# Attention's second product with probability blocks as weights and results by tokens; turned rows added on TensorE in the convolution stage

## The diff under test

In `attend` the turned probabilities become the weights, in blocks of 128 x 128, and v the moving side (65 columns: hi, a column for the denominator, lo; 33 for whole blocks), so that results lie by tokens. ScalarE scales the probabilities by 2^14 while it writes `hi`, and VectorE's subtraction does the same for `lo`. VectorE keeps the negated score and its minimum; the minimum over three parts is taken after the next step's score. GpSimd joins hi and lo and multiplies by a reciprocal from VectorE; results are stored by tokens. The masks are loaded ahead of image 2 (the first ones ahead of image 1) instead of image 3. In `mix_and_normalise` the denominators' round trip, their loads and VectorE's join and scale go; TensorE turns the stored rows into the convolution's sums, with 11 taps instead of 12; VectorE starts its sum with one tap and the bias.

```diff
-VS = 3 * HD
+VS = 2 * HD + 1
-P_SHIFT = 14 * float(np.log(2.0))
+P_SCALE = float(1 << 14)
...
-                if b == 3:
+                if b == (1 if first else 2):
                     for t in range(TG):
...
                 u = (h * GI + g) * B + b
                 pool.wait_ge(evac_ok, u + 1)
...
+                pool.tensor_tensor(out_sum[:, :, :], out_sb[b % 2][:, :, 0:HD], out_sb[b % 2][:, :, HD + 1:], ALU.add)\
+                    .then_inc(joined, 1)
...
+                pool.tensor_tensor(att_sb[b % 2][:, :, :], out_sum[:, :, :],
+                                   over[b % 2][:, :, None].to_broadcast([P, TG, HD]), ALU.mult)\
+                    .then_inc(att_ok, 1)
...
+                pool.dma_start(att_v[b, g, h], att_sb[b % 2][:, :, :]).then_inc(stored[b % 2], 16)
...
             if aj in WHOLE:
-                last = pe.matmul(out_ps[:VS, :GT], v_whole[ab][:, WHOLE.index(aj), :],
-                                 whole[aj % PART_RING], start=(aj == 0), stop=(aj == JPU - 1))
+                for t in range(TG):
+                    last = pe.matmul(out_ps[:, t, 0:HD + 1], whole[aj % PART_RING][:, t * P:(t + 1) * P],
+                                     v_whole[ab][:, WHOLE.index(aj), :], start=False, stop=False,
+                                     skip_group_check=True)
             else:
                 for part in (hi, lo):
-                    last = pe.matmul(out_ps[:VS, :GT], v_sb[ab][:, aj, :], part[aj % PART_RING],
-                                     start=(aj == 0 and part is hi), stop=(aj == JPU - 1 and part is lo))
+                    for t in range(TG):
+                        last = pe.matmul(out_ps[:, t, :], part[aj % PART_RING][:, t * P:(t + 1) * P],
+                                         v_sb[ab][:, aj, 0:VS], start=(aj == 0 and part is hi and t == 0),
+                                         stop=(aj == JPU - 1 and part is lo and t == TG - 1), skip_group_check=True)
...
                             act.wait_ge(turn_done, JPI + it * JPI + j + 1)
-
-                            act.wait_ge(av_done, it * JPI + j + 1)
                             part = (whole if tj in WHOLE else hi)[tj % PART_RING]
-                            act.activation(part[:, :], turn_ps[tj % T_RING][:, :GT], ACT.Identity)\
+                            act.activation(part[:, :], turn_ps[tj % T_RING][:, :GT], ACT.Identity, scale=P_SCALE)\
                                 .then_inc(hi_ok, 1)
...
-                            act.activation(out_sb[ub % 2][:, :], out_ps[:VS, :GT], ACT.Identity).then_inc(evac_ok, 1)
+                            act.activation(out_sb[ub % 2][:, :, :], out_ps, ACT.Identity).then_inc(evac_ok, 1)
...
-                    if part == 2:
-
-                        dve.wait_ge(score_taken, 2 + it * SPI + k + 1)
-                        part_wait(dve, passed)
-                        dve.tensor_tensor_reduce(out=junk[:, :], in0=row_max[b % 2][:, t, :], in1=shift[:, :],
-                                                 scale=-1.0, scalar=3e38, op0=ALU.add, op1=ALU.min,
-                                                 accum_out=neg_max[b % 2][:, t:t + 1]).then_inc(max_ok, 1)
+                if c % 3 == 0 and not (static and not 0 < it * SPI + k <= ITER * SPI):
+
+                    rb, rt = (k - 1) // UC % B, (k - 1) % UC // 3
+                    dve.wait_ge(score_taken, 2 + it * SPI + k)
+                    part_wait(dve, passed)
+                    dve.tensor_reduce(neg_max[rb % 2][:, rt:rt + 1], row_max[rb % 2][:, rt, :], AX.X, ALU.min)\
+                        .then_inc(max_ok, 1)
...
-                        dve.tensor_tensor(lo[tj % PART_RING][:, :], turn_ps[tj % T_RING][:, :GT],
-                                          hi[tj % PART_RING][:, :], ALU.subtract).then_inc(lo_ok, 1)
+                        dve.scalar_tensor_tensor(out=lo[tj % PART_RING][:, :], in0=turn_ps[tj % T_RING][:, :GT],
+                                                 scalar=P_SCALE, in1=hi[tj % PART_RING][:, :], op0=ALU.mult,
+                                                 op1=ALU.subtract).then_inc(lo_ok, 1)
+                    if j % JPU == OVER_AT and not (static and not JPU <= it * JPI + j < (ITER + 1) * JPI):
...
+                        dve.reciprocal(over[u % 2][:, :], out_sb[u % 2][:, :, HD]).then_inc(over_ok, 1)
...
-            sp.dma_start(denom[:, :], scr["att_sum"].rearrange("h (q n) -> (h q) n", q=P // NH)).then_inc(denom_in, 16)
-            sp.wait_ge(denom_ok, 1)
-            sp.dma_start(scr["denom"].rearrange("h (q n) -> (h q) n", q=P // NH), denom[:, :]).then_inc(denom_in, 16)
-            sp.wait_ge(denom_in, 32)
...
+                    for t in range(TG):
+                        last = pe.matmul(conv_ps[m][:, t * P:(t + 1) * P], att[par][:, t, m * P:(m + 1) * P],
+                                         ident[:, :], start=False, stop=(t == TG - 1), skip_group_check=True)
...
-                step(dve.tensor_tensor(att[par][:, 0, :, :], att[par][:, 0, :, :], att[par][:, 1, :, :], ALU.add))
-                step(dve.scalar_tensor_tensor(out=acc[:, :, :], in0=att[par][:, 0, :, :], scalar=1.0 / V_SCALE,
-                                              in1=att[par][:, 2, :, :], op0=ALU.mult, op1=ALU.mult))
-                add_taps(par, DVE_TAPS[:EARLY])
...
+                    step.mark(dve.tensor_scalar(acc[:, m, :], win[par][:, m, q // 5 * W:q // 5 * W + GT],
+                                                taps[:, m, q:q + 1], dw_b[:, m:m + 1], ALU.mult, ALU.add))
```

More of the change, by code:

```diff
@@ L146, in project_and_pack @@
     scr["v_rows"] = nc.dram_tensor("scr_v_rows", (M, C), F32, kind="Internal").ap()
+    scr["att_rows"] = nc.dram_tensor("scr_att_rows", (M, C), F32, kind="Internal").ap()
     ctx = ExitStack()
@@ L431, in attend @@
         k_sb = [s.sb(f"k{b}", [P, N], F16) for b in range(B)]
-        v_sb = [s.sb(f"v{b}", [P, JM, VS], F16) for b in range(B)]
+        v_sb = [s.sb(f"v{b}", [P, JM, VS + 1], F16) for b in range(B)]
         mask = [s.sb(f"mask{t}", [P, N]) for t in range(TG)]
@@ L436, in attend @@
         neg_max = [s.sb(f"neg_max{i}", [P, TG]) for i in range(2)]
-        shift = s.sb("shift", [P, 3])
-        junk = s.sb("junk", [P, 3])
         pair = [s.sb(f"pair{i}", [P, 2 * GT], F16) for i in range(PART_RING)]
@@ L443, in attend @@
         v_rows = [s.sb(f"v_rows{b}", [P, JM, HD]) for b in range(B)]
-        v_whole = [s.sb(f"v_whole{b}", [P, len(WHOLE), VS]) for b in range(B)]
-        out_sb = [s.sb(f"out{i}", [VS, GT]) for i in range(2)]
+        v_whole = [s.sb(f"v_whole{b}", [P, len(WHOLE), HD + 1]) for b in range(B)]
+        out_sb = [s.sb(f"out{i}", [P, TG, VS]) for i in range(2)]
+        over = [s.sb(f"over{i}", [P, TG]) for i in range(2)]
+        out_sum = s.sb("out_sum", [P, TG, HD])
+        att_sb = [s.sb(f"att{i}", [P, TG, HD]) for i in range(2)]
         ident = s.sb("ident", [P, P])
@@ L448, in attend @@
         turn_ps = [s.ps(f"turn{i}", [P, 512]) for i in range(T_RING)]
-        out_ps = s.ps("out_ps", [P, 512])
+        out_bank = s.ps("out_ps", [P, 512])
+        out_ps = out_bank[:, 0:TG * VS].rearrange("p (t v) -> p t v", v=VS)
         ident_ok = s.sem("ident_ok")
@@ L467, in attend @@
         evac_ok = s.sem("evac_ok")
+        joined = s.sem("joined")
+        over_ok = s.sem("over_ok")
+        att_ok = s.sem("att_ok")
         stored = [s.sem(f"stored{i}") for i in range(2)]
-        shift_ok = s.sem("shift_ok")
         passed = s.sem("passed")
+        OVER_AT = 6
         def splits(j):
@@ L544, in _ @@
             for b in range(B):
-                pool.memset(v_whole[b][:, :, HD:2 * HD], 0.0)
-                pool.memset(v_whole[b][:, :, 2 * HD:], 1.0)
+                pool.memset(v_whole[b][:, :, HD:], V_SCALE)
+                pool.memset(v_sb[b][:, :, HD:HD + 1], V_SCALE)
+            att_v = scr["att_rows"].rearrange("(b g t p) (h d) -> b g h p t d", b=B, t=TG, p=P, d=HD)
             def unit(h, g, b):
@@ L550, in unit @@
                 pool.wait_ge(evac_ok, u + 1)
[L551 to L556, removed]
+                part_wait(pool, passed)
+                pool.tensor_tensor(out_sum[:, :, :], out_sb[b % 2][:, :, 0:HD], out_sb[b % 2][:, :, HD + 1:], ALU.add)\
+                    .then_inc(joined, 1)
+                pool.wait_ge(stored[b % 2], 16 * ((h * GI + g) * (B // 2) + b // 2))
+                part_wait(pool, passed)
+                pool.wait_ge(joined, u + 1)
+                part_wait(pool, passed)
+                pool.wait_ge(over_ok, u + 1)
+                part_wait(pool, passed)
+                pool.tensor_tensor(att_sb[b % 2][:, :, :], out_sum[:, :, :],
+                                   over[b % 2][:, :, None].to_broadcast([P, TG, HD]), ALU.mult)\
+                    .then_inc(att_ok, 1)
+                pool.wait_ge(att_ok, u + 1)
+                part_wait(pool, passed)
+                pool.dma_start(att_v[b, g, h], att_sb[b % 2][:, :, :]).then_inc(stored[b % 2], 16)
             def parts_of_v(h, b):
```

(82 more changed lines are left out.)

## The program it belongs to

```python
attn = jnp.einsum('bhnd,bhmd->bhnm', qr, kr) + mask          # N = 2304 tokens, mask by head
out = jnp.einsum('bhnm,bhmd->bhnd', jax.nn.softmax(attn, axis=-1), vr)
out = out.transpose(0, 2, 1, 3).reshape(B, H, W, C)
out = out + lepe                                              # 5x5 depthwise convolution of v, + dw_b
x = x + (out @ Wo + bo)
t = _to_tokens(x)
t = t + _L0_ffn_ref(_ln_t(t), ...)
```

## Baseline

| | |
|---|---|
| time, median of 3 runs (lowest to highest) | 6197.18 us (6195.55 to 6207.1) |
| profiled execution: time, span | 6216.25 us, 6214.7 us |
| busy over the span | PE 88%, DVE 83%, ACT 56%, POOL 18% |
| 2000 to 3000 us (all attention), busy | PE 932.70, DVE 884.07, ACT 867.62 us; granted clock 0.98 |
| 4000 to 4200 us (all `mix_and_normalise`), busy | DVE 186.64, PE 179.17, ACT 9.36 us; granted clock 0.94 |
| constants' first load of `mix_and_normalise`, its first convolution | at 3845.25 us, at 3872.59 us |
| the subtraction for `lo` (L726), 128x384 | 551 ns, 2880 times |
| ScalarE's write of a turned block (L681), its exponential (L671) | 487 ns, 3456 times; 931 ns, 1728 times |

### Its profile

One profiled execution on the slowest core, in us unless ns is written; L12 is line 12 of the kernel. 1 busy time (PEld: TensorE's weight loads), 2 busy tenths in 40 slices (PEclk: granted clock), 3 DMA queues, 4 the chain that ended last, 5 costly groups with the idle time before them and its releaser, 6 DMA issues. The chain is left out here.

```text
span 6214.7 us, 111532 instructions
## 1 busy us (share of the span) xinstructions
PE 5446.0 (88%) x31140; PEld 4065.7 (65%) x31140; DVE 5129.5 (83%) x10720; ACT 3450.6 (56%) x6440; POOL 1125.3 (18%) x1323
## 2 busy tenths in 40 slices
PE   8978999999999999999999997888789999778780
PEld 5645767667766677677776775555478887555570
DVE  5748989889988899899888997999769884777758
ACT  4537888888888888888888885000022222111110
POOL 0001010010110110100101101311100002788810
PEclk9988999999999999999999998999889999888895
DMA  4333122222122221221222112443421112111119
GB/s 126 117 113 90 58 73 70 76 72 67 66 80 73 73 66 66 88 66 63 68 88 71 59 59 63 125 123 115 115 93 47 47 49 102 19 21 19 21 54 344
DMA packets 361677, 498.34 MB, mean 80 GB/s; under 512 B 147912, under 2 KB 282616, under 8 KB 342040
## 3 DMA queue, kind: packets, MB, share of 16 engines
q1 hardware_dynamic: 286840, 405.73, 20.4%
q0 software_dynamic: 38592, 50.29, 3.7%
q10 hardware_dynamic: 35808, 37.59, 1.7%
HBM read 359.84 MB, written 133.64 MB: 79 GB/s over the span
## 5 line engine op out<-in xcount | busy, mean ns | idle before, releaser
L635 PE MATMUL att_turn<-att_ident,att_prob 128*128 128x128 f32 x10368 | 1740.0, 277 | 181.9 <-DVE att_pair L726 170.7
L635 PEld LDWEIGHTS att_turn<-att_ident,att_prob 128*128 128x128 f32 x10368 | 1272.7, 142 | 762.7 <-DVE att_pair L726 441.0
L681 ACT ACTIVATE att_pair<-att_turn 128x384 f16<-128x384 f32 (+1 forms) x3456 | 1598.0, 487 | 299.6 <-PE att_turn L635 178.0
L710 DVE CUSTOM_DVE_ANT_0 att_prob<-att_score,att_mask 128x768 f32<-128x768 f32 x1728 | 1638.6, 948 | 139.8 <-DMA att_mask<-in_mask 120.8
L671 ACT ACTIVATE att_prob<-att_prob,att_neg_max 128x768 f32<-128x768 f32 x1728 | 1607.5, 931 | 176.4 <-issue 119.2
L726 DVE TENSOR_TENSOR att_pair<-att_turn,att_pair 128x384 f16<-128x384 f32 x2880 | 1497.8, 551 | 172.0 <-ACT att_pair L681 170.6
L605 PE MATMUL att_out_ps<-att_pair,att_v 128*96 128x384 f16 x5760 | 1390.8, 329 | 3.4 <-POOL att_v L571 3.4
L622 PE MATMUL att_score<-att_k,att_q 128*128 128x512 f16 (+1 forms) x3456 | 860.0, 331 | 87.2 <-DVE att_row_max L710 38.5
L1430 ACT ACTIVATE gat_hidden<-gat_h_ps,gat_b 128x256 f32<-128x256 f32 x576 | 241.6, 471 | 992.2 <-PE gat_h_ps L1487 992.2
L553 POOL DMA_DIRECT2D scr_att<-att_out x384 | 194.8, 507 | 2873.5 <-ACT att_out L689 2859.4
L605 PEld LDWEIGHTS att_out_ps<-att_pair,att_v 128*96 128x96 f16 x5760 | 678.5, 124 | 20.1 <-POOL att_v L571 3.6
(11 more groups left out here) (231 smaller groups left out, 4586.7 us busy)
## 6 DMA issues: line engine op xcount, KB each, us to landing
att_mask<-in_mask SPq DMA_DIRECT2D x144, 1152.0 KB, 5.2
scr_y<-gat_y SPq DMA_DIRECT2D x144, 256.0 KB
gat_list_space<-scr_y SPq DMA_DIRECT2D x36, 1024.0 KB, 12.1
mix_att<-scr_att SPq DMA_DIRECT2D x50, 384.0 KB
att_q<-scr_q_parts SPq DMA_DIRECT2D x384, 48.0 KB
att_k<-scr_k_parts SPq DMA_DIRECT2D x64, 288.0 KB
scr_att<-att_out POOLq DMA_DIRECT2D x384, 48.0 KB, 2.2
mix_win<-scr_v_pad SPq DMA_DIRECT2D x25, 576.0 KB
```

Of the source, the lines that this page charges most:

```text
L635: last = pe.transpose(turn_ps[tj % T_RING][:, t * P:(t + 1) * P], prob[tb][:, t, tj * P:(tj + 1) * P], ident[:, :])
L681: act.activation(part[:, :], turn_ps[tj % T_RING][:, :GT], ACT.Identity)\
L710: dve.tensor_tensor_reduce(out=prob[b][:, t, part * KC:(part + 1) * KC], in0=score_ps[k % 2][:, :KC], in1=mask[t][:, part * KC:(part + 1) ...
```

## On the chip

New time over old: 0.9447, so faster.

The changed kernel took 5854.25 us (median of 4 runs, 5834.99 to 5879.27) beside 6196.36 us before: a ratio of 0.9447, 95% interval 0.9409 to 0.9485. It is faster by 342 us, more than the 192 us that were forecast. The profiled execution has a span of 5833.4 us, 381 us shorter than that of before: of the two traced executions, one lies 19 us under its kernel's median and the other 20 us above.

A forecast was written before the change was run, and what follows sets the result against it. VectorE and ScalarE's handshake was taken to bound attention, TensorE close behind, and VectorE the convolution stage. From 6197 us, 155 (130 plus 25 for TensorE's slack) and 37 for convolution were subtracted: 6005 us, range 5900 to 6110.

The forecast's parts named there:

- Direction: Whole kernel: faster at 0.92, same 0.03, slower 0.05; attention's step set by the handshake of VectorE and ScalarE.
- VectorE's waits for ScalarE: Attention: 51 us per 1000, said to follow ScalarE's own stalls at loop ends (42) and mostly stay.
- The drain ahead of the minimum: Attention, VectorE: the drain ahead of the row maximum, 32 us per 1000, goes.
- The masks: Attention, VectorE: of the mask's wait, 28 us per 1000, perhaps half goes.
- TensorE's cheaper product: Attention's second product: about 0.26 us for six instead of 0.49 for two; mostly slack, 25 us added to the gain.
- The reciprocals of the denominators: Attention, VectorE: 192 reciprocals give back some 10 us per 1000 of the gain.
- The convolution stage: VectorE bound there, 187 us of 200 busy; groups and start together save 37 us.
- The groups: Convolution stage: cheaper VectorE operations save about 1.1 us in each of 24 groups, 27 us.
- The start: Convolution stage: dropping the denominators' round trip ahead of the first loads saves about 10 us.
- The rival: Attention: scaled PSUM subtraction 60 ns dearer, 2880 times, 170 us; TensorE loop stalls 50 us; 6225 us; slower 0.05.
- The length of attention: Attention taken to run from about 305 to 3835 us; savings per 1000 us applied over 3530 us.

## Afterwards

### Why the prediction was right in direction and short by almost half

The kernel got 342 us faster, from 6196 to 5854 us, where 192 were forecast. The main cause of the gain is ScalarE's loop body in attention, which the change makes shorter by 72 waits in an iteration; it is worth about half of the 342 us. Before, ScalarE stood idle for 186 us of attention, up to 6.7 us at a time, with no engine to wait for, while one of the DMA queues that carry instructions moved 5 packets in every iteration. The old kernel with only that wait taken out took 6033 us instead of 6204; the changed kernel with as many waits put in that were already fulfilled took 6011 us instead of 5854. The Trainium skill ("Runtime: NRT & Kernel Launch", section "Instruction fetch mechanics") says that a taken branch to a target outside the pages at hand stalls the engine until the page has been fetched. The traces agree: the idle time comes once or twice in an iteration, and goes and returns with the queue's packets (145 in 2000 us before, 1 without the 72 waits, 152 with 72 others). How long a body may be before this sets in was not measured.

Point by point:

- **Direction: right.** VectorE and ScalarE were named as the fullest engines, at 884 and 868 us of 1000, whose waits for each other set the pace. With most of these waits gone they are busy 974 and 961 us of 1000.
- **VectorE's waits for ScalarE: the step that failed.** The prediction saw ScalarE's stalls at loop ends (42 us of 1000; 23 more stand ahead of ScalarE's writes in the same view) behind VectorE's waits (51) and let them "mostly stay". It has no term for the wait that the change removes from ScalarE's loop. VectorE's waits for ScalarE went, from 51 to 7.5 us of 1000. Taking the 72 waits alone out of the old kernel saved 171 us and putting 72 into the changed one cost 157, about what the forecast missed (150).
- **The drain ahead of the minimum, VectorE's wait for its own last write: right.** It was put at 32 us of 1000, about 108 us. Put back alone in the changed kernel it cost 111 us.
- **The masks: about right in size, on a rough figure.** Half of 28 us of 1000, about 49 us, was expected. With the masks loaded late again the changed kernel took 42 us more by the medians, 28 by the ratios to before, with intervals that overlap. Of their waits, 73 us went and 36 came back as waits for scores; at the start of attention nothing was won.
- **TensorE's cheaper product: right in kind, too small.** Six products of 65 columns were put at 0.26 us a block instead of 0.49; both figures hold modelled ends. From start to start it is 0.18 instead of 0.32 us, nearly the same ratio. The 25 us added for it are some 40 to 70: the old kernel with the three other parts alone (ScalarE's wait gone, the minimum later, the masks earlier) took 5937 us, and there TensorE waited 0.6 us for VectorE, against 173 us in the changed kernel. Once the waits are gone the old product is the next limit. The prediction valued each part against the old limits.
- **The reciprocals of the denominators: right.** They keep VectorE busy for 31.5 us, where 10 of 1000, about 35, were allowed.
- **The convolution stage: nearly right in the sum, by luck.** 37 us were forecast, about 32 measured: 661 before and 629 us after, from the last score pass to the last joined row. Its two terms missed in opposite ways. The groups were to give 27 us; from first to last joined row they gave 11 (581 to 570). The operations themselves got cheaper as forecast (0.87 us for 1.91, 552 ns for 614), but the other taps on VectorE took 392 us beside 380, for which no run shows the cause, and its waits for TensorE's sums were 25 us beside 18. The start was to give about 10 us and gave 21: the first joined row came 59 us after the last score pass instead of 80, and 15 of the 21 us lie between the stage's first load and its first convolution.
- **The rival, a dearer scaled subtraction and stalls from TensorE's longer loop body: did not happen at its price.** The subtraction took 549 ns, the plain one 551. TensorE's own idle time ahead of the scores, put at 50 us more, rose from 24 to 37 us in attention.
- **The length of attention: off.** It was taken as 3530 us, from 305 to 3835; scoring begins about 450 us and lasts 3330. This made the forecast larger by a few us.

Put back one by one in the changed kernel, the wait, the drain and the late masks cost 157 + 111 + 42 us; with about 30 of the convolution stage this is 340 of the 342 us. That it fits so closely is partly chance, since the masks' figure is rough and the ratios to before give 28 us for it. The three together in the old kernel bring 270 us, since the old product then holds them back. So some 40 to 70 us belong to the product and to the other three alike: neither has them without the other.

### What to carry to other kernels

When a trace shows an engine idle with nothing to wait for, at a fixed spot of every loop iteration, look at the instruction queues, and count the instructions that a diff adds to or takes from that engine's loop body, waits among them. Waits that another engine's order already guarantees can cost more than they seem to: here 72 in an iteration cost 157 to 171 us. When several waits go at once, look for the next engine in line, and value its relief against the shorter step, not against the old one.

### What the runs showed of the hardware that was not expected

- ScalarE's loop body crossed from fetched anew to kept with 72 waits less: 145 instruction packets in 2000 us became 1, and 186 us of idle time in attention became none. With 72 repeated waits it was 152 packets again, and 177 us of idle time ahead of the exponentials.
- TensorE showed something like it when its loop got longer: with two more products for each split block, its own idle time ahead of the scores rose from 37 to 135 us, and the other instruction queue moved 256 packets in 2000 us instead of 81. With the changed kernel's TensorE loop as it is, that queue moved 70, 113 and 128 packets in three other runs, so the length of the loop isn't all that decides.
